# A tile order written out tile by tile, steps taken by their longest chain, and seven tiles' row sums moved to VectorE

**Trace summary.** How to read it: one execution, slowest core, us unless ns; L and a number is a source line. 1 busy time by engine, 2 the same in 40 slices (tenths; PEclk the granted TensorE clock), 3 DMA queues, 4 the chain that set the end, 5 groups by cost and what they waited for, 6 DMA issues and landing times.

```text
span 936.2 us, 10864 instructions
## 1 busy us (share of the span) xinstructions
PE 826.5 (88%) x3680; PEld 675.4 (72%) x3680; DVE 692.5 (74%) x1263; ACT 619.6 (66%) x1033; POOL 162.1 (17%) x176
## 2 busy tenths in 40 slices
PE   0399999989874999898799999979699999999998
PEld 0277788877653887676578888858488888788886
DVE  5775867779887866888886566579955655699996
ACT  4778976647996755878766645477644544577774
POOL 3212212111232100203221111043300200000000
PEclk9989999999995999989999999999899999999999
DMA  9999998767471465677676555569356555599990
GB/s 376 421 422 422 420 403 307 265 227 273 175 280 69 156 235 194 270 279 266 264 270 225 181 224 207 198 226 381 125 212 224 192 208 193 203 379 379 387 373 23
DMA packets 34760, 246.54 MB, mean 263 GB/s; under 512 B 3856, under 2 KB 3984, under 8 KB 5136
## 3 DMA queue, kind: packets, MB, share of 16 engines
q1 hardware_dynamic: 33552, 243.74, 68.5%
q10 hardware_dynamic: 1152, 2.10, 0.6%
HBM read 243.73 MB, written 2.10 MB: 263 GB/s over the span
## 4 chain that ended last, share of the span: by engine, by line
PE 67%; DVE 16%; ACT 7%; issue 4%; POOL 3%; DMA 3%; SPq 0%; ACTq 0%; POOLq 0%; DVEq 0%
PE acc L1092 20%; PE acc L1095 20%; PE acc L1094 20%; DVE lo L772 7%; PE m_ps L1074 4%; ACT hi L622 2%; DVE stats L776 2%; DMA raw<-adj_tiles 2%; ACT h L645 1%; PE o_ps L1074 1%; DVE relu_o L796 1%; ACT staged L735 1%; POOL raw L1208 1%; DMA bias<-biases 1%; ACT raw L629 1%
## 5 line engine op out<-in xcount | busy, mean ns | idle before, releaser
L772 DVE TENSOR_TENSOR lo<-raw,hi 128x1024 fp32r<-128x1024 f32 x404 | 486.9, 1230 | 168.8 <-ACT hi L622 162.2
L622 ACT CAST hi<-raw 128x1024 fp32r<-128x1024 f32 x404 | 416.8, 1050 | 237.3 <-PE acc L1095 231.8
L1092 PE MATMUL acc<-hi,s_hi 128*128 128x512 f32 x1024 | 413.2, 404 | 49.7 <-DVE lo L772 34.5
L1094 PE MATMUL acc<-lo,s_hi 128*128 128x512 f32 x1024 | 405.2, 396 | 0.0
L1095 PE MATMUL acc<-hi,s_lo 128*128 128x512 f32 x1024 | 405.1, 396 | 0.0
L1092 PEld LDWEIGHTS acc<-hi,s_hi 128*128 128x128 f32 x1024 | 196.6, 192 | 101.0 <-DVE lo L772 45.8
L1095 PEld LDWEIGHTS acc<-hi,s_lo 128*128 128x128 f32 x1024 | 196.0, 191 | 42.4
L1094 PEld LDWEIGHTS acc<-lo,s_hi 128*128 128x128 f32 x1024 | 196.9, 192 | 39.9
L1208 POOL TENSOR_TENSOR raw<-raw,ident 128x128 f32<-128x128 f32 x64 | 50.3, 815 | 175.4 <-DMA raw<-adj_tiles 98.6
L645 ACT ACTIVATE h<-x,ln_bias,ln_scale 128x128 f32<-128x128 f32 x128 | 52.7, 483 | 38.7 <-POOL ln_bias L1189 37.1
L1187 POOL TENSOR_TENSOR ln_scale<-var_eps,minus_half 128x4 f32<-128x4 f32 x24 | 34.5, 1437 | 188.6 <-DVE minus_mean L786 188.6
(11 more groups left out here) (130 smaller groups left out, 511.3 us busy)
## 6 DMA issues: line engine op xcount, KB each, us to landing
raw<-adj_tiles SPq DMA_DIRECT2D x202, 1024.0 KB, 4.9
raw<-adj_rows SPq DMA_DIRECT2D x28, 1024.0 KB, 10.6
x<-x_rows SPq DMA_DIRECT2D x1, 2048.0 KB, 7.6
out_rows<-x ACTq DMA_DIRECT2D x8, 256.0 KB, 4.4
w<-weights SPq DMA_DIRECT2D x1, 256.0 KB, 7.7
bias<-biases SPq DMA_DIRECT2D x1, 192.0 KB, 8.1
```

The source lines that it names most:

```text
L622: nc.scalar.copy(hi[:, u % SPLIT, :], raw[:, SLOT[n], hh * UNIT:(hh + 1) * UNIT]).then_inc(hi_ready, 1)
L772: nc.vector.tensor_tensor(lo[:, u % SPLIT, :], src, hi[:, u % SPLIT, :].bitcast(FP32), ALU.subtract).then_inc(lo_ready, 1)
L1092: nc.tensor.matmul(acc[bank][:], s_hi[layer % 2][:, j, :], a, start=run not in started, stop=False)
L1094: nc.tensor.matmul(acc[bank][:], s_hi[layer % 2][:, j, :], b, start=False, stop=False)
```

**Old kernel.**

| | before |
|---|---|
| median of 3 runs (lowest to highest) | 938.36 us (936.8 to 938.96) |
| the profiled execution: time, span | 937.99 us, 936.2 us |
| mean granted TensorE clock | 0.968 |
| PE (TensorE matmul) busy | 826.5 us (88%), 3680 matmuls |
| DVE (VectorE) busy | 692.5 us (74%) |
| ACT (ScalarE) busy | 619.6 us (66%) |
| POOL (GpSimd) busy | 162.1 us (17%) |
| DMA | 246.54 MB, mean 263 GB/s |
| loads of `raw` | 202 tiles, 28 pieces of rows, 1024 KB each |

**Computes.**

```python
def reference(x, adj, W0, b0, W1, b1, W2, b2, W3):   # names shortened
    norm = lambda x: jnp.maximum(_layernorm(x), 0.0)
    x = x + L0(norm(x), adj, W0, b0)   # relu(D (adj + I) D h W + b),  D = 1/sqrt(row sums of adj + I)
    x = x + L1(norm(x), adj, W1, b1)   # hyperbolic: mobius matvec and bias, logmap, adj @ ., expmap, relu, expmap
    x = x + L2(norm(x), adj, W2, b2)   # D (adj + I) D h W^T + b
    x = x + L3(norm(x), adj, W3)       # relu(adj (h W))
    return x
```

**Change tried.** The order of the tiles and of the first loads is no longer made by loops but read from two written lists: `46:1p` is tile (4, 6) for layer 1's part, `16:0e1p` serves the end of layer 0 and the part of layer 1 in one visit; `20` and `0.5` in the list of loads are a tile and a piece. The list has 230 tiles, 26 of them with two jobs; before it was 202 with 54. For seven tiles (`BY_ADDING`) VectorE adds up the rows, as it did for the diagonal tile, and the matmuls with ones are dropped for them; there are three row buffers instead of one, in `hT` and `o_sb`. `plan()` now takes, of the steps that are ready, the one with the longest chain of work behind it, instead of small steps first and then by load order.

```diff
-HELD = 6
-AHEAD = 2
-SUM_BANKS = AHEAD + 1
-def phase(r):
-    far = min(r + AHEAD, SLABS)
-    early = [(far, c) for c in range(r - 1)] if far < SLABS else []
-    return early + [(r - 1, r - 1)] + [(i, r - 1) for i in range(r, min(far, LAST) + 1)]
+SUM_BANKS = 3
+BY_ADDING = {(5, 1), (5, 3), (6, 1), (6, 3), (7, 1), (7, 3), (7, 4)}
+SPLIT_ORDER = """
+    00:0p 10:0p 20:0p 30:0p 40:0p 21:0p 31:0p 11:0p 41:0p 51:0p 22:0p 50:0p 52:0p 32:0p 42:0p 60:0e 33:0p 61:0e 43:0p 62:0e
+    53:0p 70:0e 63:0e 73:0e 72:0e 54:0p 44:0p 64:0e 71:0e 65:0e 55:0p 74:0e 46:0e 76:0e 75:0e 45:0e 34:0e 36:0e 47:0e 77:0e
+    67:0e 35:0e 66:0e 25:0e 57:0e 56:0e 13:0e 37:0e 26:0e 27:0e 12:0e 07:0e 23:0e 24:0e 15:0e 14:0e 16:0e1p 01:0e 17:0e1p
+    46:1p 15:1p 05:0e1p 07:1p 14:1p 06:0e1p 04:0e 03:0e1p 02:0e 04:1p 34:1p 36:1p 12:1p 45:1p 02:1p 27:1p 26:1p 35:1p 13:1p
+    37:1p 01:1e 23:1p 00:1e 11:1e 67:1p 22:1e 47:1p 24:1p 10:1e 25:1p 57:1p 20:1e 56:1p 31:1e 32:1e 33:1e 21:1e 40:1e2p
+    30:1e 50:1e2p 41:1e2p 55:1e 51:1e2p 44:1e 43:1e 42:1e 42:2p 53:1e2p 61:1e 52:1e2p 66:1e 54:1e2p 62:1e 62:2p 61:2p
+    64:1e2p 63:1e2p 77:1e 60:1e 65:1e2p 70:1e 73:1e 72:2p 74:1e2p 71:1e2p 75:1e2p 76:1e2p 72:1e 43:2p 73:2p 32:2p 70:2p
+    20:2p 60:2p 21:2p 55:2e 30:2p 77:2e 66:2e 31:2p 44:2e 10:2p 34:2e 67:2e 45:2e 23:2e 56:2e 33:2e 22:2e 47:2e 35:2e 57:2e
+    46:2e 37:2e3p 04:2e 26:2e 36:2e3p 24:2e 26:3p 27:2e3p 25:2e3p 34:3p 24:3p 11:2e 23:3p 07:2e 16:2e3p 03:2e 17:2e 02:2e
+    15:2e 13:2e 35:3p 00:2e 15:3p 13:3p 12:2e 05:2e3p 14:2e 17:3p 57:3p 12:3p 04:3p 03:3p 07:3p 14:3p 44:3e 06:2e3p 01:2e
+    43:3e 47:3p 56:3p 67:3p 42:3e 45:3p 32:3e 02:3p 01:3p 46:3p 76:3e 31:3e 77:3e 33:3e 30:3e 11:3e 50:3e 51:3e 75:3e 10:3e
+    41:3e 54:3e 53:3e 55:3e 40:3e 21:3e 63:3e 71:3e 52:3e 74:3e 72:3e 00:3e 65:3e 62:3e 64:3e 60:3e 73:3e 66:3e 20:3e 61:3e
+    70:3e 22:3e
+"""
+FIRST_ORDER = """
+    0.0 0.1 0.2 0.3 0.4 20 0.5 00 0.6 10 1.0 1.1 1.2 11 1.3 1.4 1.5 30 2.0 40 21 31 2.1 41 2.2 22 2.3 2.4 51 50 3.0 33 52 44
+    32 3.1 42 3.2 3.3 60 4.0 62 61 43 4.1 53 70 4.2 63 73 72 5.0 64 54 5.1 55 75 71 6.0 65 74 76 66 77
+"""
...
+def tile_order():
+    tiles = []
+    for word in SPLIT_ORDER.split():
+        at, jobs = word.split(":")
+        i, c = int(at[0]), int(at[1])
+        jobs = tuple((int(a), "part" if b == "p" else "end") for a, b in zip(jobs[::2], jobs[1::2]))
+        tiles.append((i, c, jobs, c < i and jobs[0][0] == 0))
+    return tiles
...
-    steps = [("tile", 0, 0)] + [("piece", 0, k) for k in range(LAST)]
-    for r in range(1, SLABS):
-        tiles = [("tile", i, c) for i, c in phase(r) if i != c]
-        own = [("piece", r, k) for k in range(LAST - r)]
-        row = []
-        while own or tiles:
-            if own:
-                row.append(own.pop(0))
-            if tiles:
-                row.append(tiles.pop(0))
-        row.insert(max(0, len(row) - 2), ("tile", r, r))
-        steps += row
-    return steps
-def tile_order():
-    tiles = []
-    def add(i, c, *jobs, sums=False):
-        tiles.append((i, c, jobs, sums))
-    def first(i):
-        return (0, "part" if i < HELD else "end")
-    for r in range(1, SLABS):
-        for i, c in phase(r):
-            add(i, c, first(i), sums=i != c)
...
-            add(i, c, (3, "end"))
+    return [("piece", int(word[0]), int(word[2])) if "." in word else ("tile", int(word[0]), int(word[1]))
+            for word in FIRST_ORDER.split()]
...
-SUMMED = [[g for g, t in enumerate(TILE_ORDER) if t[0] == i and t[3]] for i in range(SLABS)]
+SUMMED = [[g for g, t in enumerate(TILE_ORDER) if t[0] == i and t[3] and t[:2] not in BY_ADDING] for i in range(SLABS)]
+ADDED = [[g for g, t in enumerate(TILE_ORDER) if t[0] == i and t[3] and t[:2] in BY_ADDING] for i in range(SLABS)]
+ADDING = {g for tiles in ADDED for g in tiles}
...
-        step("DVE", 0, ("rows", i), ("landed", own), *([("deg", i - 1)] if i else []))
-        step("DVE", 0, ("row_sum", i), ("rows", i), *[("piece", i, k) for k in range(len(PIECES[i]))],
-             *([("unit", 2 * tile_at(i, c, 0) + 1) for c in range(i)]))
-        step("PE", 0, ("deg", i), ("row_sum", i), *([("deg1", i - 1)] if i else []))
-        step("DVE", 0, ("deg1", i), ("deg", i))
-        step("POOL", 0, ("dpow", i), ("deg1", i))
-        step("ACT", 0, ("s_hi", 0, i), ("dpow", i), ("h0", i), us=1.3)
-        step("DVE", 0, ("s_lo", 0, i), ("s_hi", 0, i), us=1.2)
+        free_again = [("deg", i - SUM_BANKS)] if i >= SUM_BANKS else []
+        for g in ADDED[i]:
+            step("DVE", ("add_rows", g), ("landed", ("tile", g)), *free_again, us=2.1 if g == ADDED[i][0] else 2.8)
+        step("DVE", ("rows", i), ("landed", own), *free_again, *[("add_rows", g) for g in ADDED[i]], us=2.8 if ADDED[i] else 2.1)
+        step("DVE", ("row_sum", i), ("rows", i), *[("piece", i, k) for k in range(len(PIECES[i]))],
+             *[("unit", 2 * g + 1) for g in SUMMED[i]])
...
+    line, rest, left = [], {}, {n: len(v[0]) for n, v in waiting.items()}
+    ready = ["consts"] + [("landed", n) for n in LOADS]
+    while ready:
+        name = ready.pop()
+        line.append(name)
+        for other in follows.get(name, []):
+            left[other] -= 1
+            if not left[other]:
+                ready.append(other)
+    for name in reversed(line):
+        longest = max([rest[other] + (HANDOVER if total[other][0] != total.get(name, [None])[0] else 0.0) for other in follows.get(name, [])] + [0.0])
+        rest[name] = longest + (total[name][1] if name in total else 0.0)
+    for i in FINISH[LAYERS - 1]:
+        soon = min(RUNS[LAYERS - 1, i, "end"][-1] + 4, len(TILE_ORDER) - 1)
+        for name in ("sum", "turn", "x", "send"):
+            rest[name, LAYERS - 1, i] = max(rest[name, LAYERS - 1, i], rest["unit", 2 * soon + 1])
     end("consts", 10.0)
-    urgency_of = lambda name: (0, 0) if total[name][1] == 0 else total[name][1]
...
-            name = min((n for n in names if waiting[n][1] <= at), key=lambda n: (urgency_of(n), waiting[n][1]))
+            name = min((n for n in names if waiting[n][1] <= at), key=lambda n: (-rest[n], waiting[n][1]))
...
+        if name[0] == "add_rows" and ("lo", 2 * name[1] + 1) in ended:
+            put_away(("tile", name[1]), free[e])
...
-        row_part = hT
+        row_part = [hT, *o_sb]
...
+                    if old[1] in ADDING:
+                        sp.wait_ge(added_rows, count("DVE", "add_rows", old[1]))
...
+            def add_rows(i, own, this):
+                total = row_part[i % SUM_BANKS]
+                first = this == ADDED[i][0] if ADDED[i] else True
+                if first:
+                    if i >= SUM_BANKS:
+                        dve.wait_ge(deg_ready, i - SUM_BANKS + 1)
+                    link(row_step, nc.vector.tensor_tensor(total[:], own[:, 0:SLAB], own[:, SLAB:2 * SLAB], ALU.add))
+                else:
+                    dve.wait_ge(added_rows, count("DVE", "add_rows", ADDED[i][ADDED[i].index(this) - 1] if this in ADDED[i] else ADDED[i][-1]))
+                for t in range(2 if first else 0, TILES - 1):
+                    link(row_step, nc.vector.tensor_tensor(total[:], total[:], own[:, t * SLAB:(t + 1) * SLAB], ALU.add))
+                return nc.vector.tensor_tensor(total[:], total[:], own[:, (TILES - 1) * SLAB:], ALU.add)
...
-                    if i:
-                        dve.wait_ge(deg_ready, i)
-                    link(row_step, nc.vector.tensor_tensor(row_part[:], own[:, 0:SLAB], own[:, SLAB:2 * SLAB], ALU.add))
-                    link(row_step, nc.vector.tensor_tensor(row_part[:], row_part[:], own[:, 2 * SLAB:3 * SLAB], ALU.add))
-                    nc.vector.tensor_tensor(row_part[:], row_part[:], own[:, 3 * SLAB:4 * SLAB], ALU.add).then_inc(rows_added, 1)
+                    add_rows(i, own, g).then_inc(rows_added, 1)
+                if name == "add_rows":
+                    g = which[0]
+                    i = TILE_ORDER[g][0]
+                    dve.wait_ge(landed[SLOT["tile", g]], 16 * lap(("tile", g)))
+                    add_rows(i, raw[:, SLOT["tile", g], :], g).then_inc(added_rows, 1)
...
-                if sums:
+                if g in SUMMED[i]:
...
```

More of the change, by code:

```diff
@@ L34 @@
 SERIES = [1.0 / 11, 1.0 / 9, 1.0 / 7, 1.0 / 5, 1.0 / 3]
-HELD = 6
-AHEAD = 2
-SUM_BANKS = AHEAD + 1
-def phase(r):
-    far = min(r + AHEAD, SLABS)
-    early = [(far, c) for c in range(r - 1)] if far < SLABS else []
-    return early + [(r - 1, r - 1)] + [(i, r - 1) for i in range(r, min(far, LAST) + 1)]
-def first_loads():
-    steps = [("tile", 0, 0)] + [("piece", 0, k) for k in range(LAST)]
-    for r in range(1, SLABS):
-        tiles = [("tile", i, c) for i, c in phase(r) if i != c]
-        own = [("piece", r, k) for k in range(LAST - r)]
-        row = []
-        while own or tiles:
-            if own:
-                row.append(own.pop(0))
-            if tiles:
-                row.append(tiles.pop(0))
-        row.insert(max(0, len(row) - 2), ("tile", r, r))
```

(130 more changed lines are left out.)

**Effect.** Change in run time: -4.5%.

The changed kernel takes 895.28 us (893.37 to 897.87, 4 runs) against 937.93 us before (4 runs): a ratio of 0.9547, 95% interval 0.9516 to 0.9579, 43 us less. The profiled execution has a span of 891.6 us, before 936.2, and a mean granted TensorE clock of 0.992, before 0.968.

The account below looks back on a forecast made before the run. TensorE was taken to bound the kernel, unevenly, busy 826.5 of 936.2 us. From 938 us, 13 less for row sums, 30 less for gaps and 13 more for crowded VectorE and the later first degree gave 908 us, range 884 to 932.

Parts of the forecast that it names:

- a finer mix of slabs and layers: Order of tiles: mixing slabs and layers more finely can put other tiles into TensorE's bad stretches; 30 us less.
- The gaps: TensorE's idle time outside the first 50 us, about 70 us, worst from 250 to 300 us; about 40% goes, 30 us.
- the largest sum of waits: TensorE's waits, from 250 to 300 us and elsewhere: most are for VectorE's low halves, 34.5 us in 27 waits.
- The row sums: Seven tiles' row sums, 56 matmuls at about 0.23 us, leave TensorE: 13 us less.
- VectorE as a second limit: VectorE rises from 692.5 to about 781 us, with little slack on one-job tiles; 13 us more, later first degree included.
- the later start: First 50 us: nine loads instead of eight stand ahead of the first degree; part of the 13 us more.
- The rival for a slower kernel (960 us): VectorE's added 88 us fall where it is already busy, 35 us end TensorE's waits, old gaps stay; slower had chance 0.10.

**Why the prediction was right, and where its reasons fell short.**

**The outcome.** 908 us was forecast, 884 to 932, faster with 0.86; 895.28 us was measured, against 937.93 before. The side and the range held; the gain is 43 us where 30 were forecast. That the number came out is in part luck: the reason given for the gain, the order of the tiles, made none by itself.

**The main cause: the orders and the choice of steps, only as a pair.** The choice of steps is the rule by which `plan()` picks among the steps that are ready: longest chain of work behind them, instead of small steps first. With the row sums left on TensorE, the written orders and the new choice together took 900.15 us (ratio 0.9607, 0.9581 to 0.9632). The written orders without the new choice took 938.88 us (1.0012, 0.9995 to 1.0028) and the choice without the orders 934.3 us (0.9963, 0.9948 to 0.9978). Separate effects would have added up to about 3 us, not 37. The prediction gave all of it to the order ("a finer mix of slabs and layers can put other tiles into such gaps") and had no term for the choice of steps. That step failed: with the choice put back and all else kept, the kernel took 948.6 us, 11 us slower than before.

| row sums on | order | steps chosen by | us | ratio to before, 95% interval |
|---|---|---|---|---|
| TensorE | loops | small first (kernel before) | 937.9 | 1 |
| TensorE | written | small first | 938.9 | 1.0012 (0.9995 to 1.0028) |
| TensorE | loops | longest chain | 934.3 | 0.9963 (0.9948 to 0.9978) |
| TensorE | written | longest chain | 900.2 | 0.9607 (0.9581 to 0.9632) |
| VectorE | written | small first | 948.6 | 1.0133 (1.0111 to 1.0155) |
| VectorE | loops | longest chain | 925.4 | 0.9871 (0.9855 to 0.9886) |
| VectorE | written | longest chain (the change) | 895.3 | 0.9547 (0.9516 to 0.9579) |

The eighth kernel, VectorE's row sums with the loops and small steps first, was not run. All rows but the first also have three row buffers instead of one and other estimates for some of GpSimd's steps in `plan()`; what these do was not tried apart. The second and third rows have them too and lie within 4 us of the kernel before, so by themselves they explain little of the 43 us.

**Why they need each other.** The waits of TensorE after the first 50 us give the reading. The choice by longest chain lets the low halves (`lo`) go ahead of small steps that can wait; in the new order this took the waits for them from 41.5 to 23.6 us. The part of these waits in which the high half was done and VectorE was at another step fell from 35 to 18 us. In the old order the waits for low halves fell to 22.6 us, from 34.5 in the kernel before, but waits for the next features (`s_lo`) rose to 26.7 us, from 2.9; in the new order these were 7.4. So TensorE's idle time after the first 50 us was 70.4 us before, 70.1 with the orders alone, 67.4 with the choice alone, and 39.9 with both. That the old order lacks tiles which need none of the late features, and that the new one has them, is read from these lists and from the fact that neither half gains alone; no run varied single tiles.

**The gaps (30 us forecast, with the clock lost in them).** This size nearly held, if not its cause: it was some 34 us, 23.8 of idle time and about 10 of the clock. Outside the first 50 us, where TensorE was idle for 39.3 us before and 42.0 after, idle time fell from 70.4 to 46.6 us, 23.8 less. The handover from layer 0 to layer 1 alone had 16.8 us of waits between 276 and 298 us, with a granted clock of 0.59; after, TensorE was busy there for 21.0 of 22 us at 1.00. The prediction named the low halves as the largest sum of waits there as well; in truth they ended only 2.6 us of TensorE's waits between 250 and 300 us, and two steps of the handover, in VectorE and ScalarE, ended the 16.8. Busy time fell by 23.5 us; 56 matmuls at 0.23 us explain 12.9 of it, and the other 10 or so are an estimate of what the higher clock (0.992 for 0.968) gave back.

**The row sums (13 us forecast).** TensorE's busy time did fall by this much (14.9 us with the row sums as the only difference), but 6.6 us came back as idle time, so the profiled execution fell by 8.3 us and the median by 4.9. Here, taking work off the busiest engine was not worth its full length, as the engine that took it over feeds the first. With small steps first, the same row sums on VectorE made the kernel slower, 938.9 to 948.6 us.

**VectorE as a second limit (13 us forecast as a loss, with the later start).** This term was too large. VectorE's busy time rose by 77.5 us to 770.0 (88 were forecast), yet TensorE's waits for low halves fell from 34.5 to 25.1 us. The work went into VectorE's idle time: ahead of the low halves this was 168.8 us before and 58.9 after. The start cost 2.7 us (39.3 to 42.0 us idle in the first 50): the wait for the first degree rose from 27.0 to 32.5 us, and the next wait, for the first features, fell from 12.3 to 9.5. So the sum of the profiled executions is 12.9 us less for the row sums, some 34 less for gaps and clock, and 2.7 more for the start: 44.6 us less, where the forecast had 13 and 30 less and 13 more.

**The rival for a slower kernel (960 us)** supposed that the added work of VectorE would end TensorE's waits. It comes near the truth of one variant, the 948.6 us of the change without its choice of steps: there two tiles' row sums stand back to back on VectorE, no low half is made for 6 us, and TensorE idles for 5.28 us. Between 50 and 200 us that kernel has three such pairs of row sums. By longest chain the change has one, from 92.8 us on, and no wait for low halves stands there.

**What stays open.** With the choice by longest chain on VectorE alone the kernel took 923.1 us, so VectorE's sequence gives 25.5 of the 53.3 us between 948.6 and 895.3. The remaining 27.8 us need the same choice on ScalarE, TensorE or GpSimd; the runs don't tell which. TensorE's waits for low halves fell from 45.8 to 36.4 us with VectorE's share of the choice and to 25.1 us with all of it. Nor was the list of first loads tried apart from the order of the tiles.

**What to carry to other kernels.**

An order of work and the rule by which engines pick from it should be changed and measured together: here, with the row sums left on TensorE, each alone moved the time by 0.4% at most, and both by 4%. A profile whose waits for one input shrink is not faster yet; look whether the same time returns as a wait for another input, and whether other work was ready in that place. More loads and more work on a second engine were cheap here (28 tiles more, and 77.5 us more of busy VectorE) as they fell into its idle time; where they delayed what feeds the bottleneck, the kernel became slower.

**What the runs showed of the hardware.**

An idle stretch can cost more than its length. In the kernel with the choice of steps undone the granted clock was 1.00 before the wait of 5.28 us. After it the matmuls followed one another every 0.43 us (185.92, 186.35 and so on to 188.06) at a granted clock of 0.50 (185 to 188 us), and then every 0.22 to 0.23 us (188.58 - 188.36) at 1.00 (189 to 192 us): these are the two levels of the clock, 1.2 and 2.4 GHz. The first seven matmuls took 3.03 us to 188.36, where seven at 0.23 us would take 1.6, so by this estimate the wait cost another 1.4 us. After a shorter wait in the changed kernel TensorE went on at the higher level:

```profile
161.74 0.50 PE L1064 MATMUL m_ps<-hi,mean_r 128*128 128x512 f32 x1 [1.22 <-DVE lo L749]
162.08 0.40 PE L1064 MATMUL m_ps<-lo,mean_r 128*128 128x512 f32 x1
162.31 0.39 PE L1064 MATMUL m_ps<-hi,mean_r 128*128 128x512 f32 x1
```

The two matmuls behind the wait of 1.22 us start 0.23 us apart (162.31 - 162.08), and the granted clock from 161.7 to 165 us was 1.00.

At the higher level matmuls of 512 columns followed one another every 0.23 us (0.92 for four), each with a weight load of its own. The Trainium skill, "TensorE: Matmul & The Clock Gate", section "Wait — 56ns, not 53.3ns?", gives 426.7 and 215.7 ns from start to start of back-to-back matmuls of 512 columns at the two levels; the lower level agrees, the higher one is some 6% longer here, and the measurement decides.

VectorE's add of 512 float32 took 693 ns in the kernel before. The Trainium skill, "VectorE: DVE Perf Modes", in its section on the TRN2 errata, measures 691 ns for it, and this trace agrees. The means of 704 and 720 ns for adds into `o_sb` in the changed kernel mix two prices: of the 30 adds 26 took 0.68 to 0.69 us and four 0.83 to 0.84. All four ran, two by two, while GpSimd worked on tiles of 128 x 128:

```profile
95.00 3.99 POOL L1198 TENSOR_TENSOR raw<-raw,ident 128x128 f32<-128x128 f32 x4 [6.85 <-DVE hT L762]
156.62 3.98 POOL L1198 TENSOR_TENSOR raw<-raw,ident 128x128 f32<-128x128 f32 x4 [6.54 <-DVE o_sb L762]
```

Outside such stretches no add of rows took over 0.70 us, in this trace, in that of the kernel before and in that with the choice of steps undone. No run took GpSimd's work away, so the overlap as the cause is argued and not shown.
